# Query and key weights on two DMA queues, small groups rearranged, later one-hot masks from 16-bit operands in pairs of columns

## The diff under test

The query and key weights are cut by the half of the contracted dimension, one half on the queue of SyncE and one first on that of ScalarE. The filling matmuls ahead go from 18 to 22. The scores of the last query and the transposes of its exponentials and of the last key move to later places, two copies of transposed exponentials go from VectorE to ScalarE, and the counted values of group 1 are shared out anew. The masks of groups 7 to 13 are formed from a bf16 iota with every element doubled (`steps`) and bf16 positions (`pos_bf`), in pairs of columns; that of group 14 moves to GpSimd, whose two masks are written in the same layout. The counts of groups 9 to 15 go to another bank. The special products of row 129 stand ahead of the large groups, and the first gathers of table rows stand behind group 12 instead of 14.

```diff
-HOT_POOL = [NG - 1]
-HOT_AFTER = {0: (7, 8), 1: (9,), 2: (10,), 3: (11, 12), 4: (13,), 5: (14,)}
+HOT_POOL = [NG - 1, NG - 2]
+HOT_AFTER = {0: (7, 8), 1: (9,), 2: (10,), 3: (11,), 4: (12,), 5: (13,)}
...
+AT_POS = AT_IOTA + P
+AT_STEPS = AT_POS + NB // 2
...
+AT_KEYS = HOT_AT[NG - 1] + GB * P // 2
...
-        kT = part(region, 3848, QUADS, NPOS + 1)
...
+        kT = part(flat, AT_KEYS, QUADS, NPOS + 1)
+        steps = flat[:, AT_STEPS:AT_STEPS + P].bitcast(BF16).rearrange("p (q b) -> p q b", b=2)
+        pos_bf = flat[:, AT_POS:AT_POS + NB // 2].bitcast(BF16)
...
-            return flat[:, HOT_AT[i]:HOT_AT[i] + n].bitcast(BF16).rearrange("p (b q) -> p b q", b=GB)
+            return flat[:, HOT_AT[i]:HOT_AT[i] + n].bitcast(BF16).rearrange("p (c q b) -> p c q b", c=GB // 2, b=2)
...
-            sp.dma_start(x_sb, x).then_inc(ld_x, 16)
...
-            for i in range(2):
-                sp.dma_start(w_qk_sb[:, :, :, D * i:D * (i + 1)],
-                             w_qk.rearrange("p k (j n) -> p k j n", j=2)[:, :, :, D * i:D * (i + 1)]).then_inc(ld_w[i], 16)
+            sp.dma_start(x_sb, x).then_inc(ld_x, 16)
+            sp.dma_start(w_qk_sb[:, 0], w_qk.rearrange("p k (j n) -> p k j n", j=2)[:, 0]).then_inc(ld_w[0], 16)
...
-            fill(18, bank[3])
+            fill(22, bank[3])
...
             def queries_keys(g):
-                pe.wait_ge(ld_w[g // 2], 16)
...
+                        pe.wait_ge(ld_w[k], 16)
...
-            for i in range(3, G1 - 1):
+            for i in range(3, G1):
...
-            pe.wait_ge(qd_ready, 1)
-            for g in range(QUADS):
-                last = mm(bank[0][0:H, HW:HW + NPOS], Qd[:, g, :], kT[:, g, 0:NPOS], start=(g == 0), stop=(g == QUADS - 1))
-            last.then_inc(q129_ps, 1)
-            early_counts(G1 - 1)
...
+            def last_query():
+                nc.tensor.transpose(bank[0][0:H, D:D + P], Es[:, :, P], ident)
+                pe.wait_ge(qd_ready, 1)
+                for g in range(QUADS):
+                    last = mm(bank[0][0:H, HW:HW + NPOS], Qd[:, g, :], kT[:, g, 0:NPOS], start=(g == 0), stop=(g == QUADS - 1))
+                last.then_inc(q129_ps, 1)
...
             def last_key():
+                pe.wait_ge(count_sb, 1)
...
-                nc.tensor.transpose(bank[0][0:H, 0:P], Es[:, :, P], ident).then_inc(etk_ps, 1)
-                nc.tensor.transpose(bank[0][:, P:P + H], E129[:, 0:P], ident[0:H, 0:H]).then_inc(etk_ps, 1)
+                nc.tensor.transpose(bank[1][:, P:P + H], E129[:, 0:P], ident[0:H, 0:H]).then_inc(etk_ps, 1)
...
+                o = bank[1] if i <= G1 + 1 else bank[0]
...
-                    last = mm(bank[1][0:w, b:b + 1], onehot(i)[:, b - GB * i, :], ones_bf, start=True, stop=True)
+                    last = mm(o[0:w, b:b + 1], onehot(i)[:, (b - GB * i) // 2, :, b % 2], ones_bf, start=True, stop=True)
...
-                    last = mm(bank[1][0:H, 256:257], is129.to_broadcast([P, H]), ones_bf, start=True, stop=True)
+                    last = mm(o[0:H, 256:257], is129.to_broadcast([P, H]), ones_bf, start=True, stop=True)
...
-            pe.wait_ge(et_dve, 4)
-            pe.wait_ge(et_act, 2)
+            pe.wait_ge(et_dve, 2)
+            pe.wait_ge(et_act, 4)
...
-                if g == 1:
-                    last_value()
-                if g == 2:
-                    last_key()
-                    pe.wait_ge(vb_sb, 1)
-                    mm(bank[1][:, NE:NB], zero_bf.to_broadcast([P, P]), zero_bf.to_broadcast([P, NB - NE]), start=True, stop=True)
+                    last_query()
...
+                if g == 1:
+                    last_value()
+                if g == 2:
+                    pe.wait_ge(vb_sb, 1)
+                    mm(bank[1][:, NE:NM], zero_bf.to_broadcast([P, P]), zero_bf.to_broadcast([P, NM - NE]), start=True, stop=True)
...
                 if g == 3:
-                    pe.wait_ge(count_sb, 1)
+                    pe.wait_ge(q129_exp, 1)
+                    mm(bank[0][:, NM:NB], zero_bf.to_broadcast([P, P]), zero_bf.to_broadcast([P, NB - NM]), start=True, stop=True)
+                if g == 5:
+                    last_key()
...
+            act.dma_start(w_qk_sb[:, 1], w_qk.rearrange("p k (j n) -> p k j n", j=2)[:, 1]).then_inc(ld_w[1], 16)
...
+            act.wait_ge(ld_hot, 16)
+            A(steps, iota.unsqueeze(2).to_broadcast([P, P, 2]), ACT.Copy).then_inc(steps_set, 1)
...
+            act.wait_ge(et_ps, 2)
+            A(ET[:, 4:8, :].rearrange("p h q -> p (h q)"), bank[3][:, :], ACT.Copy).then_inc(et_act, 1)
+            ET_last = ET[:, 8:16, :].rearrange("p (j h) q -> p j h q", j=2)
+            act.wait_ge(et_ps, 3)
+            A(ET_last[:, :, 0:2, :], bank[4].rearrange("p (j h q) -> p j h q", j=2, h=2), ACT.Copy).then_inc(et_act, 1)
...
-            def cv_small_part(g):
+            def cv_small_part(g, lo=0, hi=6):
...
-                for i in range(6):
+                for i in range(lo, hi):
...
-                last.then_inc(cvs_act, 1)
+                return last
+            def cv_small_whole(g):
+                cv_small_part(g).then_inc(cvs_act, 1)
+            act.wait_ge(count2_sb, 1)
+            act.wait_ge(v_small_sb, 2)
+            act.wait_ge(qd_ready, 1)
+            cv_small_part(1, 0, 2)
...
-            act.wait_ge(count2_sb, 1)
-            act.wait_ge(v_small_sb, 2)
-            act.wait_ge(q129_ps, 1)
-            cv_small_part(1)
+            cv_small_part(1, 2, 4).then_inc(cvs_act, 1)
...
-                    cv_small_part(g + 2)
+                    cv_small_whole(g + 2)
...
+                    A(ETk, bank[0][0:H, D:D + P], ACT.Copy).then_inc(etk_sb, 1)
...
-                if g == 2:
-                    act.wait_ge(etk_ps, 2)
-                    A(ETk, bank[0][0:H, 0:P], ACT.Copy).then_inc(etk_sb, 1)
-                    A(ET129[:, :], bank[0][:, P:P + H], ACT.Copy).then_inc(etk_sb, 1)
...
+            act.wait_ge(etk_ps, 1)
+            A(ET129[:, :], bank[1][:, P:P + H], ACT.Copy).then_inc(etk_sb, 1)
...
+            V.tensor_copy(pos_bf, pos)
...
+            dve.wait_ge(steps_set, 1)
...
-                V.tensor_tensor(onehot(i), iota[:, 0:w].unsqueeze(1).to_broadcast([P, GB, w]),
-                                pos[:, cols].unsqueeze(2).to_broadcast([P, GB, w]), ALU.is_equal).then_inc(hot_dve, 1)
+                V.tensor_tensor(onehot(i), steps[:, 0:w, :].unsqueeze(1).to_broadcast([P, GB // 2, w, 2]),
+                                pos_bf[:, cols].rearrange("p (c b) -> p c b", b=2).unsqueeze(2).to_broadcast([P, GB // 2, w, 2]), ALU.is_equal).then_inc(hot_dve, 1)
...
-            early_hots(5)
+            for i in range(5, G1):
+                early_hots(i)
...
-                score_maxima(i)
-            early_hots(6)
-            for i in range(6, 8):
...
+            score_maxima(6)
...
-            for i in range(2):
-                dve.wait_ge(et_ps, i + 1)
-                V.tensor_copy(ET[:, 4 * i:4 * i + 4, :].rearrange("p h q -> p (h q)"), bank[2 + i][:, :]).then_inc(et_dve, 1)
+            score_maxima(7)
+            dve.wait_ge(et_ps, 1)
+            V.tensor_copy(ET[:, 0:4, :].rearrange("p h q -> p (h q)"), bank[2][:, :]).then_inc(et_dve, 1)
...
-            dve.wait_ge(et_ps, 3)
-            V.tensor_copy(ET_last[:, :, 0:2, :], bank[4].rearrange("p (j h q) -> p j h q", j=2, h=2)).then_inc(et_dve, 1)
...
-            dve.wait_ge(q129_ps, 1)
-            V.tensor_reduce(qmax, bank[0][0:H, HW:HW + NPOS], axis=AX.X, op=ALU.max, negate=True).then_inc(q129_max, 1)
...
-                for i in HOT_AFTER.get(g, ()):
-                    hots(i)
...
+                    dve.wait_ge(q129_ps, 1)
+                    V.tensor_reduce(qmax, bank[0][0:H, HW:HW + NPOS], axis=AX.X, op=ALU.max, negate=True).then_inc(q129_max, 1)
+                for i in HOT_AFTER.get(g, ()):
+                    hots(i)
...
-            V.tensor_copy(count[:, NM:NB], bank[1][:, NM:NB]).then_inc(count_sb, 1)
-            V.tensor_copy(c129, bank[1][0:H, 256:257]).then_inc(count_sb, 1)
+            V.tensor_copy(count[:, NM:NB], bank[0][:, NM:NB]).then_inc(count_sb, 1)
+            V.tensor_copy(c129, bank[0][0:H, 256:257]).then_inc(count_sb, 1)
...
-            LOWS = {(7, 1): (0,), (8, 0): (1,), (8, 2): (2,), (8, 3): (3,), (9, 0): (4,), (9, 2): (5,), (9, 3): (6,),
+            LOWS = {(7, 3): (0,), (8, 0): (1,), (8, 2): (2,), (8, 3): (3,), (9, 0): (4,), (9, 2): (5,), (9, 3): (6,),
...
+            specials()
...
-                    if g == G1 and q == 0:
-                        specials()
...
-            for i in HOT_POOL:
-                for b in range(GB):
-                    last = G.tensor_scalar(onehot(i)[:, b, :], iota[:, 0:hot_width(i)], pos[:, GB * i + b:GB * i + b + 1], None, ALU.is_equal)
-                last.then_inc(hot_pool, 1)
-            for i, (b, T) in enumerate(PICKS):
-                last = G.tensor_scalar(pick_at[:, i:i + 1], pos[:, b:b + 1], float(OFFSET[b] - T * P), None, ALU.add)
```

(38 more changed lines are left out.)

## What the kernel has to compute

```python
pos = _positions(input)                  # 128 x 128 tokens -> position ids, at most 129 distinct
h = jnp.take(weights, pos, axis=0)       # token [128, 128, 256]
h = h + attention(_layernorm(h))         # 16 heads of 16, sequence axis 0, batch axis 1
# ffn: softmax router over 8 experts, top 6, experts of width 128, a shared one of 256
h = h + ffn(_layernorm(h))
# ffn: y = sum over picked experts of weight * (silu(x @ wg) * (x @ wu)) @ wd, plus the shared expert
```

## Where the time went without the edit

| | before |
|---|---|
| median of 3 runs | 897.82 us (897.72 to 898.68) |
| the profiled execution | 896.86 us, span 895.0 us |
| PE busy | 879.0 us (98%) |
| VectorE busy | 702.2 us (78%) |
| ScalarE busy | 325.6 us (36%) |
| GpSimd busy | 535.8 us (60%) |
| core's granted TensorE clock, mean | 0.998 |

### Profiler output for the unedited kernel

The page is one execution under the profiler, slowest core; times in us unless marked ns, Lnnn a source line. Parts: engine busy times, 40 slices in busy tenths (PEclk is TensorE's granted clock), DMA queues, the critical chain, the costliest instruction groups (busy, mean ns, idle before and its releaser), DMA issues.

```text
span 895.0 us, 17991 instructions
## 1 busy us (share of the span) xinstructions
PE 879.0 (98%) x6374; PEld 850.6 (95%) x6374; DVE 702.2 (78%) x1729; ACT 325.6 (36%) x727; POOL 535.8 (60%) x576
## 2 busy tenths in 40 slices
PE   8799999999999999999999999999999999999998
PEld 6699899999999999999999999999999999999998
DVE  5878677887887878878878778788788787787875
ACT  3668533333333333332332332333333333323322
POOL 6447454666666656666566566666665665666643
PEclk9999999999999999999999999999999999999999
DMA  8900010222122221221221212212212212122112
GB/s 296 360 31 1 21 34 19 47 86 73 53 83 59 65 85 39 80 82 44 84 71 54 83 46 80 84 42 83 78 48 83 69 56 83 43 82 78 48 67 71
DMA packets 33421, 66.96 MB, mean 75 GB/s; under 512 B 4722, under 2 KB 23796, under 8 KB 32948
## 3 DMA queue, kind: packets, MB, share of 16 engines
q1 hardware_dynamic: 23300, 39.77, 11.9%
q0 software_dynamic: 9312, 25.44, 10.6%
q10 hardware_dynamic: 720, 0.59, 0.3%
HBM read 31.96 MB, written 33.82 MB: 73 GB/s over the span
## 4 chain that ended last, share of the span: by engine, by line
PE 91%; DVE 2%; issue 0%; ACT 0%; DVEq 0%
PE psum L693 28%; PE psum L694 27%; PE psum L695 27%; PE psum L812 3%; PE psum L680 2%; PE psum L725 2%; PE psum L735 1%; PE psum L737 1%; DVE region L1348 1%; PE psum L795 0%; DVE region L1371 0%; PE psum L816 0%; DVE region L1387 0%; DVE region L1345 0%; DVE region L1350 0%
## 5 line engine op out<-in xcount | busy, mean ns | idle before, releaser
L1548 POOL TENSOR_TENSOR hid_lo<-region,hid_hi 128x384 fp32r<-128x384 f32 x220 | 223.9, 1018 | 242.3 <-ACT hid_hi L1052 241.6
L693 PE MATMUL psum<-xT_hi,wgu_hi 128*128 128x384 f32 x880 | 295.8, 336 | 0.0
L694 PE MATMUL psum<-xT_lo,wgu_hi 128*128 128x384 f32 x880 | 295.4, 336 | 0.0
L695 PE MATMUL psum<-xT_hi,wgu_lo 128*128 128x384 f32 x880 | 295.3, 336 | 0.0
L1052 ACT ACTIVATE hid_hi<-region 128x384 fp32r<-128x384 f32 x220 | 115.7, 526 | 408.7 <-DVE region L1371 408.7
L693 PE MATMUL psum<-wdn_hi,hid_hi 128*128 128x256 f32 x660 | 192.5, 292 | 1.7 <-DVE region L1387 1.0
L695 PE MATMUL psum<-wdn_hi,hid_lo 128*128 128x256 f32 x660 | 185.8, 282 | 0.0
L694 PE MATMUL psum<-wdn_lo,hid_hi 128*128 128x256 f32 x660 | 185.6, 281 | 0.0
L693 PEld LDWEIGHTS psum<-xT_hi,wgu_hi 128*128 128x128 f32 x880 | 165.7, 188 | 0.3 <-ACT ctxT L1010 0.3
L694 PEld LDWEIGHTS psum<-xT_lo,wgu_hi 128*128 128x128 f32 x880 | 165.7, 188 | 0.0
L695 PEld LDWEIGHTS psum<-xT_hi,wgu_lo 128*128 128x128 f32 x880 | 165.2, 188 | 0.0
(11 more groups left out here) (192 smaller groups left out, 1025.2 us busy)
## 6 DMA issues: line engine op xcount, KB each, us to landing
out<-region SPq DMA_DIRECT2D x20, 768.0 KB, 3.3
compact_rows<-keep SPq DMA_DIRECT2D x1, 8448.0 KB, 25.6
compact_rows<-region SPq DMA_DIRECT2D x21, 256.0 KB, 2.2
ctxT<-in_w_ffn SPq DMA_DIRECT2D x3, 1280.0 KB, 11.6
compact_rows<-region SPq DMA_DIRECT2D x21, 128.0 KB, 1.7
region<-compact_rows,out_idx POOLq DMA_INDIRECT x125, 3.3
region<-biased_rows,table_idx POOLq DMA_INDIRECT x66, 2.7
region<-in_w_qk SPq DMA_DIRECT2D x2, 512.0 KB, 8.4
```

The costliest lines, as they stand in the source:

```text
L693: mm(o, lhs[0], rhs[0], start=start, stop=False)
L694: mm(o, lhs[0], rhs[1], start=False, stop=False)
L695: return mm(o, lhs[1], rhs[0], start=False, stop=stop)
L1548: G.tensor_tensor(hid_lo[:, slot, :], hid[:, j % 2, :], hid_hi[:, slot, :].bitcast(F32), ALU.subtract).then_inc(hlo_done, 1)
```

## Expected

The change acts in the first 110 us; behind them TensorE hardly waits, so its gains come off the end. Gains of 0.5 + 1.3 + 1.4 + 0.9 + 0.9 = 5.0 us of 897.8 give 892.8 us, between 889.3 and 896.4.

## Measured

The kernel now needs 0.94% more time.

The changed kernel took 906.64 us in the median of 8 runs (902.37 to 909.26), the kernel before beside it 898.25 us (8 runs, 895.95 to 899.71): a ratio of 1.0094, interval 1.0070 to 1.0119, so it is slower by 8.4 us where 5.0 us less were forecast.

A forecast was written before the change was run, and what follows sets the result against it.

The forecast's parts named there:

- The gathers' term: Large groups: row gathers no longer ahead of GpSimd's last values, where TensorE stands still for 0.9 us: 0.9 us gain.
- Start: Opening loads: weights sooner on two queues cancel later constants, identity and iota; longer filling wins some clock: 0.5 us gain.
- Transposed scores: Last query's 1.06 us leaves; two copies go to ScalarE, removing most of the 1.0 us L610 wait: 1.3 us gain.
- Small groups: Waits for last key (1.3 us) and values go, masks cheaper, against last query's 1.06 us returning: 1.4 us net gain.
- Specials: Large groups: special products leave the place where TensorE waited 0.9 us for VectorE: 0.9 us gain.
- The strongest way to a slower kernel: Constants and iota 3 us late, 1 us more clock loss, masks no cheaper: about 900 us; slower given 0.05.

The follow-up runs named there:

- the repeat: The changed kernel once more with no edit, beside the kernel before on one chip: 904.81 us in the median of 6, ratio 1.0089 (1.0066 to 1.0112).

## Afterwards

### Why the prediction was wrong

The forecast was 892.8 us (889.3 to 896.4), 5.0 us less than before, added up from gains at the start, in the transposed scores, in the small groups, from the special products and from the gathers. The main cause of the measured 8.4 us more is the move of the first three row gathers on GpSimd from behind group 14 to behind group 12. With that move alone undone, the kernel took 896.23 us, level with the kernel before (ratio 1.0006, 0.9984 to 1.0029); with that move alone made in the kernel before, it took 901.76 us, 5.2 us above it. In the trace the index copy, its wait and three gather issues hold GpSimd from 83.12 to 87.98 us, and the counted values of group 13, which TensorE takes up 0.1 us after their end, come that much later. TensorE stands still for 4.94 us, and then gets half its clock until 96 us. What the 8.4 us hold beyond this is further time at half clock, whose cause was narrowed down and not found (see the end of this section).

Point by point:

- **The gathers' term was the step that failed.** The prediction said that gathers out of the way of GpSimd's last values would give 0.9 us. That part came true: the 0.96 us gap ahead of group 15 went. But a move has two ends, and the cost at the new place was put at nothing. The sum in the traces is +4.84 us of later start, +2.52 us at half clock and -1.07 us in the rest, which make the 6.29 us by which the first expert matmul is late. GpSimd does stand idle for 2 us at 79.4 us, but that is a wait for ScalarE ahead of the values, and the values behind it had nothing to spare: they ended at 85.87 us, where TensorE had run out of other work at 85.86 us.
- **The clock raised the price of the gap by half.** With 22 filling matmuls in the gap the clock stayed at 1.00 and the way from group 13 to the first chunk fell from 28.92 to 26.29 us. So the half clock came from TensorE's standing still and cost 2.6 us. The Trainium skill, page "TensorE: Matmul & The Clock Gate", Part 1, says that the array runs at half rate once it has been idle and regains full rate by sustained work; the trace agrees, 2.05 us for a block that takes 1.13 us at full clock in the same place.
- **Start, a gain of 0.5 us expected: 0.75 us lost.** The first query matmuls started at 10.91 us and not 10.16. The identity matrix landed late (TensorE waited 0.95 us for it), and ScalarE, which waits for the key and query biases and iota that stand behind half a megabyte of weights, copied the transposed table only at 10.49 us. The longer filling was to keep the clock up. In the profiled execution it did not: 0.70 from 12 to 16 us, 0.73 before. Whether it does so more often is open: of the five traces with 22 filling matmuls four held 1.00 there, of the three with 18 one did.
- **Transposed scores, a gain of 1.3 us expected: 1.3 us.** The small sums (L610, now L617) start at 24.30 instead of 24.87 us, though the start had lost 0.75 us. The size is in part luck. The last query's 1.06 us did leave this place, but the wait of the small sums for VectorE, most of which was to go, only fell from 0.96 to 0.78 us; and these two parts as forecast add up to more than the 1.3 us that were put down.
- **Small groups, a gain of 1.4 us expected: 1.35 us lost.** From the small sums to the large ones it takes 49.82 - 24.30 = 25.52 us, before 49.04 - 24.87 = 24.17 us. The masks did become half as dear (534 ns instead of 1035 ns for 848 elements), as the page "VectorE: DVE Perf Modes" of the Trainium skill has it for operations on two 16-bit tensors whose elements lie side by side (section on mode 2x_1P). Nothing came of it, because the masks of groups 12 and 13 were also moved one small group later: each now stands behind the division that waits for TensorE, and TensorE waits for the mask ahead of its next product. That made two new waits, 2.3 us together. With the two masks one group earlier both waits went and the large sums started 1.33 us earlier than with the gathers alone put back, but the medians did not tell the two kernels apart. The copy of the last key's transposed exponentials stood behind another wait and held the large sums 0.78 us more, and 1.65 us went in a gap that the profile assigns to nothing; with the old start put back this gap was not in the trace, so it may belong to the start. The strided weight loads cost nothing: 0.69 us for 16 counts of 66 and 74 rows, 0.68 us before.
- **Specials, a gain of 0.9 us expected: 0.8 us.** From the large sums to the same place at 80.38 us it takes 30.56 us, before 31.34 us. These 0.8 us, the 1.3 us of the transposed scores, the 0.75 us and the 1.35 us lost cancel: at 80.38 us the two profiled executions stand at the same block.

The strongest way to a slower kernel that the prediction named (constants some 3 us late, 1 us of clock lost, masks no cheaper, 900 us in all) was real only in the first 0.75 us of its late start; the masks did get cheaper.

What stays open: 6.29 us in the profiled executions less 0.69 us in the chunks make 5.6 us of span, where the medians differ by 8.4 us (7.6 us in the repeat). Times of the changed kernel run from 902 to 909 us, and the granted clock accounts for the spread. An estimate, the part of the clock that was missing times the span, gives 5.4 us for the execution of 902.37 us (clock 0.994) and 13.6 us for that of 909.26 us (0.985): 8.2 us apart, where the times are 6.9 us apart. The repeat's trace, of an execution of 903.55 us, has further stretches at lower clock between 19 and 23 us and between 43 and 50 us; with gathers and start put back a trace has one from 45 to 59 us. Such losses need neither the moved gathers nor the changed start. A mean clock of 0.992 or less stood in 3 of 10 executions with the gathers put back and in 9 of 12 with the old start put back too, but in none of 41 of the kernel before and in none of 5 with only the gathers moved. So they come with what is left of the change, most likely the rearranged work up to the large sums, where the traces have them; that was not shown by a run of its own. Which part of them does it was not found. It need not be a gap: in the repeat's trace the clock fell at 19 us, when TensorE had worked without a gap since 10.91 us, lately on counts of one column. When the clock is kept the rest of the change gains a little: with the gathers put back the four executions at 0.998 or more have a median of 895.36 us, the 20 such of the kernel before beside them 896.37 us.

### What to carry to other kernels

When work is moved to another place in an engine's list, look up at the new place what that engine delivers next and how long before its use it is ready: here 4.9 us of gathers were put ahead of values that had nothing to spare, though the engine stood idle for 2 us shortly before. Price a gap of several microseconds on TensorE with the half clock behind it, here 2.6 us on top of 4.9 us. And when an operation is made cheaper, keep its place: two masks at half price, each formed one group later, cost 2.3 us of waits.

### What was not expected of the hardware

- A gap of 4.9 us on TensorE was followed by a granted clock of 0.50 in every trace that had it (until 96.06, 94.68 and 97.44 us), and by a clock of 1.00 when the gap was filled with matmuls of zeros.
- The time that the opening fill takes differs from execution to execution of the same code: 22 filling matmuls took 6.54 us and 7.25 us in two traces of the changed kernel; with 6.54 us the clock fell to 0.70 at 12 to 16 us and the first 24 query matmuls took 4.61 us, with 7.25 us it held 1.00 there and they took 2.95 us, and fell to 0.66 at 18 to 22 us.
- Issuing three row gathers holds GpSimd for 4.86 us: 0.18 us for the copy of the indices, 0.92 us until the first issue, then 1.21, 0.95 and 0.95 us with 0.3 us between them.
